# A last chunk's V moved behind two chunks of U, and half as many warm-up products ahead of one role's loads

### Which function is being tuned?

```python
h = relu(x @ W1 + b1)
alpha = softmax(h @ W2 + b2)              # 8 weights per token
vx  = einsum('krd,bsd->bskr', V, x)       # 8 maps of rank 64: 512 rows
uvx = einsum('kdr,bskr->bskd', U, vx)
out = einsum('bsk,bskd->bsd', alpha, uvx)
x = layernorm(x + out)
```

### What was edited?

The second role's loads wait for 30 unread products in place of 60. In both roles the last V is computed for the first two chunks of the last group (256 tokens), then U of these two chunks, then V of the last chunk in four units of 128 columns, with its alpha factors ready in a new tile `asl`, and then U of the last chunk. Two deferred layernorm parts are emitted between those four units, and one is no longer emitted inside the last bank pair.

```diff
+    asl = tile("asl", 512, F32, at["late"] * K1)
...
-        for i in range(60):
-            t_go = mm(ST[:, :], vr[0].ap(0, 128), vr[0].ap(0, 512), True, True, [z], inc=(i == 59))
+        for i in range(30):
+            t_go = mm(ST[:, :], vr[0].ap(0, 128), vr[0].ap(0, 512), True, True, [z], inc=(i == 29))
         P.wait("gpsimd", [t_go])
...
-    def vx_unit(t, j, banks, mid=None, spread=None):
+    def vx_unit(t, j, banks, mid=None, spread=None, sp_ap=None):
...
-            e = v_tt(vx[j].ap(t0, w), bank[:, 0:w], asp.ap(0, w), ALU.mult, [m, spread[0], ot_end, *xb_mm])
+            e = v_tt(vx[j].ap(t0, w), bank[:, 0:w], sp_ap or asp.ap(0, w), ALU.mult, [m, spread[0], ot_end, *xb_mm])
...
             ln2_second(c)
-            behind.pop(0)()
             u_part(c, 2, 1536, 512, parts[1][:, :], [ms[1]])
...
+    t_last = (t[0] + t[1] - 128, 128)
+    t = (t[0], t[1] - 128)
     for j in range(3):
         vx_unit(t, j, pb2)
...
     vx_unit(t, 3, pb2, mid, spread)
-    cs = chunks_of(second_g)
-    todo += [("u", c, h2) for c in cs for h2 in range(2)]
+    for j in range(4):
+        m = mm(ST[:, j * 128:j * 128 + 128], cbs.ap(256 + j * 128, 128, 0, 16), aT.ap(t[1], 128, 0, 16), True, True,
+               [at2, t_cb] + fr(ST) if j == 0 else [], inc=(j == 3))
+    spread_last = s_copy(asl.ap(0, 512), ST[:, :], [m])
+    set_free(ST, spread_last)
+    todo += [("u", c, h2) for c in chunks_of(second_g) for h2 in range(2)]
     while todo:
         u_step(3, len(todo) == 1)
+        if len(todo) == 2:
+            for j in range(4):
+                vx_unit(t_last, j, pb2, None, [spread_last], asl.ap(j * 128, 128))
+                if behind and j in (1, 2):
+                    behind.pop(0)()
     while behind:
         behind.pop(0)()
```

### What did one profiled run look like?

The page is one execution under the profiler, slowest core; times in us unless marked ns, Lnnn a source line. Parts: engine busy times, 40 slices in busy tenths (PEclk is TensorE's granted clock), DMA queues, the critical chain, the costliest instruction groups (busy, mean ns, idle before and its releaser), DMA issues.

```text
span 872.4 us, 14254 instructions; the slowest of 8 cores (866.3 to 872.4 us)
## 1 busy us (share of the span) xinstructions
PE 818.3 (94%) x5379; PEld 413.0 (47%) x5379; DVE 307.9 (35%) x703; ACT 289.4 (33%) x611; POOL 142.9 (16%) x209
## 2 busy tenths in 40 slices
PE   3679999999999999999999999989899999999994
PEld 1224444544555555545555545444444444445551
DVE  1002221111035544554455444454455530011235
ACT  0011211111135545655466545454201221122334
POOL 0540000000102222212121302122011120000124
PEclk9899999999999999999999999999999999999997
DMA  2599995500742044504260504207949439004126
GB/s 29 81 171 168 174 195 97 98 0 1 160 82 49 2 98 91 103 3 98 50 131 15 112 35 97 98 1 154 240 97 210 74 68 215 8 1 97 49 97 193
DMA packets 16059, 81.59 MB, mean 94 GB/s; under 512 B 1904, under 2 KB 2800, under 8 KB 9328
## 3 DMA queue, kind: packets, MB, share of 16 engines
q0 software_dynamic: 12672, 65.90, 41.0%
q1 hardware_dynamic: 3168, 14.44, 5.0%
q10 hardware_dynamic: 144, 0.26, 0.1%
HBM read 139.15 MB, written 7.34 MB: 168 GB/s over the span
## 4 chain that ended last, share of the span: by engine, by line
PE 89%; DMA 3%; issue 3%; ACT 1%; DVE 1%; POOL 1%; DVEq 0%; ACTq 0%; POOLq 0%
PE p L254 58%; PE no L254 20%; PE st L254 4%; PE aw L254 3%; PE tb L254 3%; DMA xfp_b<-xt_pre 3%; POOL xfp_b L308 1%; POOL ws_b L308 0%; POOL x_b L1291 0%; ACT sqd_b L301 0%; DVE vr_b L295 0%; ACT rr_b L298 0%; ACT ofm_b L298 0%; ACT vr_b L304 0%; DVEq L1448 0%
## 5 line engine op out<-in xcount | busy, mean ns | idle before, releaser
L254 PE MATMUL p<-s_b,xfm_b 128*128 128x512 bf16 x896 | 202.5, 379 | 0.0
L254 PEld LDWEIGHTS p<-s_b,xfm_b 128*128 128x128 bf16 x896 | 86.4, 98 | 97.5
L254 PE MATMUL p<-x2fm_b,s_b 128*128 128x384 bf16 (+1 forms) x384 | 72.4, 343 | 0.0
L254 PE MATMUL p<-s_b,ofm_b 128*128 128x512 bf16 x272 | 64.8, 393 | 5.9 <-ACT ofm_b L298 5.9
L591 POOL TENSOR_TENSOR ng_b<-ng_b,gt_b 128x512 f32<-128x512 f32 x28 | 35.5, 1268 | 129.2 <-ACT gt_b L298 93.9
L254 PE MATMUL p<-xfm_b,wq_b 128*128 128x512 bf16 (+1 forms) x256 | 52.6, 360 | 0.8 <-issue 0.8
L254 PEld LDWEIGHTS p<-x2fm_b,s_b 128*128 128x128 bf16 x384 | 36.2, 97 | 30.4 <-issue 0.8
L254 PE MATMUL p<-xfm_b,wk_b 128*128 128x512 bf16 (+1 forms) x256 | 50.2, 353 | 0.0
L621 POOL TENSOR_SCALAR dg_b<-cbs,psf_b 128x128 bf16<-128x128 bf16 x48 | 28.4, 601 | 125.3 <-DVE psf_b L274 70.6
L254 PEld LDWEIGHTS p<-s_b,ofm_b 128*128 128x128 bf16 x272 | 26.7, 101 | 37.7 <-issue 10.5
L254 PE MATMUL no<-s_b,ofm_b 128*128 128x512 bf16 x176 | 39.9, 379 | 0.0
(11 more groups left out here) (185 smaller groups left out, 1174.9 us busy)
## 6 DMA issues: line engine op xcount, KB each, us to landing
s_b<-w1p POOLq DMA_DIRECT2D x10, 1024.0 KB, 12.5
s_b<-wvp POOLq DMA_DIRECT2D x8, 1024.0 KB, 14.1
s_b<-wgp POOLq DMA_DIRECT2D x8, 1024.0 KB, 9.7
s_b<-wop POOLq DMA_DIRECT2D x8, 1024.0 KB, 15.0
x_b<-x_main SPq DMA_DIRECT2D x7, 1024.0 KB, 8.8
y<-x_b SPq DMA_DIRECT2D x12, 512.0 KB, 3.6
xpre_b<-x_pre POOLq DMA_DIRECT2D x9, 512.0 KB, 71.0
wq_b<-wqp POOLq DMA_DIRECT2D x4, 1024.0 KB, 8.9
```

Of the source, the lines that this page charges most:

```text
L254: return t.matmul(out, lhsT, rhs, start=start, stop=stop, is_transpose=tp, skip_group_check=skip)
```

### How long did it take before?

| | |
|---|---|
| time, median of 3 runs | 871.93 us (871.8 to 873.3) |
| the profiled execution's own time; its span | 873.99 us; 872.4 us |
| spans of the first role, cores 0, 2, 4, 6 | 869.5, 869.9, 872.0, 870.5 us |
| spans of the second role, cores 1, 3, 5, 7 | 868.0, 866.3, 872.4, 866.7 us |
| busy on core 5: TensorE, VectorE, ScalarE, GpSimd | 94%, 35%, 33%, 16% |
| chain that ended last, core 5 | TensorE 89%, DMA 3%, issue 3% |

### Did it help?

About level: a run takes 0.19% less time than it did.

The changed kernel takes 870.83 us (median of 20 runs) against 872.24 us for the one before, timed beside it, a ratio of 0.9981 with a 95% interval of 0.9975 to 0.9988. Timed again in a later round it took 870.84 against 872.59 us, 0.9979 (0.9970 to 0.9988). So it is faster by 0.19 to 0.21%, that is by 1.4 to 1.8 us, where 3.0 us were forecast.

The account below looks back on a forecast made before the run. Both roles were taken to set the time together (872.4 and 872.0 us), the first role's end by its store backlog. First role: 872.0 + 0.3 - 3.5 + 0.5 - 0.3 = 869.0; forecast 868.9 us, range 865.8 to 871.6.

Parts of the forecast that it names:

- this backlog: End of core 4: transfers run to 872.0 us after the last normalization at 862.0, and this store backlog sets the end.
- A gain in one role alone is worth 0.4 us.: Whole kernel: core 5 ended at 872.4 us and core 4 at 872.0, so one role's gain alone brings 0.4 us.
- The second role starts its loads 6.5 us sooner, and nearly all of that reaches its end.: Second role's start: 30 fewer unread products start loads about 6.5 us sooner; nearly all reaches its end, as transfers bound it.
- The second role's earlier loads cost the first role's start 0.3 us.: First role's start: about 0.36 MB less loaded, 2.3 us of loading, but TensorE has pieces in hand, so 0.3 us lost.
- Moving V by a third costs 0.5 us on TensorE.: End, last chunk's V: 128-column products with a weight load each and evictions queued on VectorE between U's, plus 0.5 us.
- for VectorE to read a bank: Last chunk's V: in the strongest slower case it stalls on its two banks and VectorE; 3 us of stalls, near 874.
- One deferred layernorm part fewer in the last pair gives 0.3 us.: End, last pair: it is freed of one deferred layernorm part, minus 0.3 us.
- The earlier stores are worth 3.5 us.: End, last group: V's last third moves behind U of the first two chunks, whose results are stored 3.5 us sooner.
- the sum's 3.0 us: First role's end: 872.0 + 0.3 - 3.5 + 0.5 - 0.3 = 869.0 us.
- The base: First role's end: the sum starts from 872.0 us, where core 4 ended in the profile.

### Why was the prediction right in direction and too large in size?

The cause of the measured gain: the last rows used to queue behind earlier stores, slowed by those of the neighbour core, and now they hardly do. In the kernel before, transfers went on for 8.5 us after the last normalization of a first-role core (mean of four), in core 4 for 10.0 us, at a DMA share of 1.00 and 238 to 261 GB/s; in the changed kernel it is 5.5 us. With the stores of the three chunks ahead of the last one left out it is 5.0 us in the old order of V and U and 5.2 us in the new one. So nearly all of the backlog is gone. The prediction named this backlog; that it also hangs on when the neighbour stores it did not see.

Point by point:

- *"A gain in one role alone is worth 0.4 us."* This failed. With 30 products alone, the second role's last normalizations came 8.4 us sooner (mean), the first role's compute did not move sooner at all (862.4 against 862.0), and the kernel still gained 2.0 us (870.94 against 872.98). The second role's end was itself worth the 0.4 us named: over 18 executions of the kernel before, the longest core of all took 871.37 us in the mean and the longest of the first role 870.93. The other 1.5 us came from the first role, whose longest core fell to 869.39 with its own work no sooner. What had changed for it is that its neighbour no longer stored at the same time: in 860 to 864 us its four cores moved 328 to 369 GB/s, where they had moved 238 to 343. The new order alone gave the same time (870.75) in another way: it left less behind the last normalization (5.4 us against 6.2), which came 0.6 us later. The two halves draw on one backlog, and it can be cleared once only.
- *The second role starts its loads 6.5 us sooner, and nearly all of that reaches its end.* Right: the unread products took 15.5 us before and 8.7 after (means of four cores), 6.8 us less, and core 5 had the loaded panel that it waits for (xfp) 8.4 us sooner. The second role's spans fell by 5.7 us (867.8 to 862.1, means over 21 executions of the kernel before and 11 of the changed one), and in the changed kernel a first-role core was the longest in every one of 30 executions.
- *The second role's earlier loads cost the first role's start 0.3 us.* TensorE's waits for its first weights (ws) in the first role were 1.0 us in the mean before and 1.3 after, but also 1.0 with the 30 products alone and 1.1 with the new order alone. One profile per kernel can't tell 0.3 us from none.
- *Moving V by a third costs 0.5 us on TensorE.* Too small: it was 1.5 us. From the first V unit of the last group to the last U product, core 4 took 26.1 us before (829.70 to 855.78) and 27.6 after (830.16 to 857.77); core 0 shows the same 26.1 and 27.6. Two waits are 1.2 us of it: 0.6 for ScalarE's copy of the transposed alpha behind the now shorter V units (256 columns), which the prediction did not have, and 0.6 for VectorE to read a bank, which it had.
- *One deferred layernorm part fewer in the last pair gives 0.3 us.* The stretch from the last product to the last normalization fell from 6.2 to 5.3 us, 0.9 us; how much of this is the removed part and how much VectorE having no U results queued up was not tried. Together with the 1.5 us and a last group that began 0.3 us later, which one profile can't tell from none, the last normalization came 0.9 us later (mean of four), where the prediction had 0.5 us (0.3 + 0.5 - 0.3).
- *The earlier stores are worth 3.5 us.* The transfers behind the last normalization fell by 3.0 us in the mean of the two profiles.

So the first role's spans fell by 2.1 us (-3.0 + 0.9) in the profiles and not by 3.0, and the time by 1.4 to 1.8. (The forecast of 868.9 us is the sum's 3.0 us off 871.93, the median known then.) The base was off as well: 872.0 us was the worst first-role core of one execution, which took 873.99 us where the median was 872.24, and its three sisters ended at 869.5 to 870.5. It gained 3.7 us, and core 2 only 0.6. Over 21 executions of the kernel before and 11 of the changed one, timed side by side, the first role's mean span fell by 1.4 us (869.8 to 868.5), and the longest of the eight cores, which ends the kernel, by 2.0 us. What core 4 had too much goes with its low store rate: 238 GB/s, and 253 for its neighbour, where the other six cores moved 271 to 343; why just this pair was so slow no run shows. Below 5.0 us of transfers nothing was to be had with a last chunk of 1 MB, and the later normalization takes back 0.9 us: with the earlier stores left out in both, the old order of V and U was faster than the new one, 869.59 against 870.20 us.

The Trainium skill bears on this meeting of two cores' stores: "HBM Reference" (section "Specifications (TRN2)") says that the two cores of a domain share its bandwidth and that a core streaming alone measures well above the share of about 358 GB/s that each gets with both streaming. The traces agree in kind, while the paired rate is lower: in 860 to 864 us of the kernel before, with both roles storing at DMA shares of 0.89 to 1.05, each core had 238 to 343 GB/s, and core 2 of the changed kernel moved 400 GB/s at a share of 1.02 while its neighbour moved 23.

### What carries over to other kernels?

When cores that share no data end together, put the last stores of one where the other is silent: the time that a neighbour's stores cost does not show in the chain of waits, only in the GB/s, read beside the DMA share, behind the last instruction. Two changes that draw on the same backlog don't add up; before summing them, find the floor (here 5.0 us of transfers for the last 1 MB) and what each costs elsewhere. And take the gain on the slowest core of one execution with care when its sisters are 2 us faster.

### What did the runs show of the hardware?

Both cores of a pair storing float32 rows at once moved 238 and 253 GB/s in the same 4 us of the kernel before (cores 4 and 5), each with a DMA share of about 1.00; another pair (cores 0 and 1) moved 343 and 311 GB/s at 1.02 and 1.01. With the neighbour silent, core 4 moved 328 GB/s at a share of 0.83 with the 30 products alone, and core 2 of the changed kernel 400 GB/s at 1.02 beside a neighbour at 23:

```profile
856.00:860.00 4.00, 2.35 (x11) 0.88 (x9) 3.05 (x8) 1.73 (x3) 2.11 (x4) 1.00 1.02 400
```

The share of busy time thus does not tell whether a core's DMA engines run at their own pace or are held up: it was about 1.00 at 238 and at 400 GB/s. The last store of 256 KB in core 4 landed 8.5 us after its issue in the kernel before and 3.2 us after it in the changed kernel.
